# The hidden layer's Gelu in place in PSUM, its rounding on ScalarE, and the batch loop written out

**Profiler page.** One profiled execution on the slowest core, in us unless ns is written; L12 is line 12 of the kernel. 1 busy time (PEld: TensorE's weight loads), 2 busy tenths in 40 slices (PEclk: granted clock), 3 DMA queues, 4 the chain that ended last, 5 costly groups with the idle time before them and its releaser, 6 DMA issues.

```text
span 322.2 us, 6227 instructions
## 1 busy us (share of the span) xinstructions
PE 294.2 (91%) x2126; PEld 283.0 (88%) x2126; DVE 255.5 (79%) x802; ACT 144.0 (45%) x281; POOL 79.8 (25%) x70
## 2 busy tenths in 40 slices
PE   3947969989699999999999999999999999999785
PEld 2736859889599999999999999999999999998775
DVE  2899899999988887897686977977768878536774
ACT  1334252544111729763316377644227396612531
POOL 1490054106261021910010206600010229001020
PEclk9987997999889999999999999999999999999999
DMA  6996060030000001460000015500000002000010
GB/s 194 360 314 235 0 202 4 4 129 2 0 2 0 2 34 34 136 201 1 2 0 3 1 35 163 180 24 0 0 0 0 34 33 67 0 2 1 0 35 33
DMA packets 18350, 19.83 MB, mean 62 GB/s; under 512 B 2708, under 2 KB 17560, under 8 KB 18328
## 3 DMA queue, kind: packets, MB, share of 16 engines
q1 hardware_dynamic: 18328, 19.55, 18.8%
HBM read 17.45 MB, written 2.10 MB: 61 GB/s over the span
## 4 chain that ended last, share of the span: by engine, by line
PE 72%; DVE 18%; issue 6%; ACT 1%; DMA 1%; DVEq 0%; SPq 0%
PE acc L650 19%; PE s_ps L482 18%; PE e_ps L482 14%; PE e_ps L477 11%; PE acc L676 9%; DVE pt_lo L878 2%; DVE cT_lo L878 1%; DVE junk L993 1%; DVE xT_lo L878 1%; PE e_ps L581 1%; DVE tmp L1048 1%; DMA wraw<-in_L_xattn_Wk_dram 1%; DVE qT_lo L873 1%; DVE pt_lo L1103 1%; DVE mbias L1026 1%
## 5 line engine op out<-in xcount | busy, mean ns | idle before, releaser
L650 PE MATMUL acc<-pt_hi,c_hi 128*128 128x256 f32 (+1 forms) x208 | 62.3, 300 | 0.0
L650 PE MATMUL acc<-pt_hi,c_lo 128*128 128x256 f32 (+1 forms) x208 | 58.7, 282 | 0.0
L650 PE MATMUL acc<-pt_lo,c_hi 128*128 128x256 f32 (+1 forms) x208 | 58.7, 282 | 0.0
L482 PE MATMUL s_ps<-cT_hi,qT_hi 128*128 128x400 f32 (+1 forms) x128 | 48.7, 381 | 6.3 <-DVE cmax L928 3.7
L743 ACT ACTIVATE pt_hi<-e_ps 128x512 fp32r<-128x512 f32 (+1 forms) x64 | 31.6, 512 | 35.9 <-PE e_ps L477 35.7
L453 POOL TENSOR_TENSOR xr<-xr,tb 128x256 f32<-128x256 f32 x16 | 13.7, 874 | 130.5 <-DVE xn L984 130.5
L878 DVE TENSOR_TENSOR pt_lo<-e_ps,pt_hi 128x512 fp32r<-128x512 f32 (+1 forms) x64 | 36.7, 585 | 11.3 <-ACT pt_hi L743 9.5
L482 PE MATMUL s_ps<-cT_lo,qT_hi 128*128 128x400 f32 (+1 forms) x128 | 45.4, 355 | 0.0
L482 PE MATMUL s_ps<-cT_hi,qT_lo 128*128 128x400 f32 (+1 forms) x128 | 45.3, 354 | 0.0
L427 POOL TENSOR_TENSOR c_lo<-raw,c_hi 128x1024 fp32r<-128x1024 f32 (+1 forms) x16 | 31.5, 2000 | 37.4 <-ACT c_hi L765 37.4
L928 DVE CUSTOM_DVE_ANT_0 probs<-s_ps,mbias 128x402 f32<-128x402 f32 (+1 forms) x64 | 36.4, 570 | 4.7 <-issue 4.7
(11 more groups left out here) (129 smaller groups left out, 652.6 us busy)
## 6 DMA issues: line engine op xcount, KB each, us to landing
raw<-in_ctx_dram SPq DMA_DIRECT2D x4, 1536.0 KB
mask_i<-in_mask_SxS_ik_dram SPq DMA_DIRECT2D x4, 800.5 KB, 8.6
xl<-in_x_dram SPq DMA_DIRECT2D x4, 512.0 KB, 4.1
xr<-in_x_dram SPq DMA_DIRECT2D x4, 512.0 KB, 4.1
out_dram<-xr SPq DMA_DIRECT2D x8, 256.0 KB, 2.1
w1raw<-in_L_ffn_W_dram SPq DMA_DIRECT2D x1, 1024.0 KB, 9.0
w2raw<-in_L_ffn_W_dram SPq DMA_DIRECT2D x1, 1024.0 KB, 5.0
raw<-in_ctx_dram SPq DMA_DIRECT2D x4, 65.0 KB
```

Of the source, the lines that this page charges most:

```text
L482: ins = nc.tensor.matmul(ps, l, r, start=start and i == 0, stop=stop and i == len(parts) - 1)
L650: ins = nc.tensor.matmul(acc[h][:, d * D:(d + 1) * D], l, r, start=k == 0 and d == 0 and i == 0, stop=k == KT - 1 and d == DC - 1 and i == ...
```

**Timings so far.**

| what | value |
| --- | --- |
| time, median of 3 runs | 325.95 us (325.32 to 326.78) |
| the profiled execution | 324.02 us, span 322.2 us |
| TensorE matmul busy | 294.2 us, 91% of the span |
| VectorE busy | 255.5 us, 79% |
| ScalarE busy | 144.0 us, 45% |
| GpSimd busy | 79.8 us, 25% |
| chain that ended last, by engine | PE 72%, DVE 18%, issue 6% |

**Reference program.**

```python
x = x + tanh(g_xattn) * xattn(layernorm(x), ctx, ctx, mask)
x = x + tanh(g_ffn) * ffn(layernorm(x))

def xattn(Q, K, V):                      # one head of width 256, scale 1 / sqrt(16)
    q = Q @ Wq + bq;  k = K @ Wk + bk;  v = V @ Wv + bv
    p = softmax(where(mask == 0, -1e9, q @ k.T * scale))
    return (p @ v) @ Wo + bo

def ffn(x):                              # ternary(w): -1, 0 or 1 by mean(abs(w))
    h = gelu(x @ ternary(W1).T + b1)     # 512 x 1024 for each batch
    return h @ ternary(W2).T + b2
```

**Modification.** ScalarE writes the Gelu back into the tile's PSUM bank in place of the SBUF tile `hid`, waits for its own two Gelus, and then rounds the whole tile from PSUM into `pt_hi`. VectorE no longer copies; it subtracts `pt_hi` from the tile in PSUM. `hid` goes, and with it ScalarE's wait for one of its four places; its space stays as a region for the weights' preparation. On every engine the loop over the middle batches becomes plain code for each batch, with constants in the place of register values.

```diff
-        self.first = isinstance(b, int) and b == 0
-        self.last = isinstance(b, int) and b == BATCH - 1
+        self.first = b == 0
+        self.last = b == BATCH - 1
...
-        hid, tmp_at = region("hid", [P, 4, TOK], F32)
+        _, tmp_at = region("w2_space", [P, 4, TOK], F32)
...
             def hidden(at, i):
 
+                h, g = divmod(i, 4)
                 name = f"H{i}"
+                ps = e_ps[at.bank(name)]
                 act.wait_ge(e_full, at.use(name) + 1)
-                if i >= 4:
-
-                    act.wait_ge(e_free, at.use(f"H{i - 4}") + 1)
                 for j in range(2):
-                    f = 2 * (i % 4) + j
-                    ins = nc.scalar.activation(hid[:, i % 4, j * D:(j + 1) * D],
-                                               e_ps[at.bank(name)][:, j * D:(j + 1) * D],
+                    f = 2 * g + j
+                    ins = nc.scalar.activation(ps[:, j * D:(j + 1) * D], ps[:, j * D:(j + 1) * D],
                                                ACT.Gelu, bias=b1c[:, f:f + 1])
-                ins.then_inc(e_hi, 1)
+                ins.then_inc(h_gelu, 1)
+
+                act.wait_ge(h_gelu, at.b * 8 + (i + 1))
+                nc.scalar.activation(
+                    pt_hi[:, 2 * g:2 * g + 2, 2 * h * P:2 * (h + 1) * P],
+                    ps[:].rearrange("p (f q) -> p f q", f=2), ACT.Identity).then_inc(e_hi, 1)
...
-            def hidden_parts(at, i):
+            def hidden_low(at, i):
 
                 h, g = divmod(i, 4)
-                src = hid[:, i % 4, :].rearrange("p (f q) -> p f q", f=2)
+                name = f"H{i}"
                 dst = (slice(None), slice(2 * g, 2 * g + 2), slice(2 * h * P, 2 * (h + 1) * P))
-                dve.wait_ge(e_hi, at.hi(f"H{i}") + 1)
-                nc.vector.tensor_copy(pt_hi[dst], src).then_inc(h_hi, 1)
-                dve.wait_ge(h_hi, at.b * 8 + (i + 1))
-                nc.vector.tensor_tensor(pt_lo[dst], src, f32(pt_hi[dst]),
-                                        ALU.subtract).then_inc(e_free, 1)
+                dve.wait_ge(e_hi, at.hi(name) + 1)
+                nc.vector.tensor_tensor(
+                    pt_lo[dst], e_ps[at.bank(name)][:].rearrange("p (f q) -> p f q", f=2),
+                    f32(pt_hi[dst]), ALU.subtract).then_inc(e_free, 1)
...
-            batch(0)
-            with pe.Fori(1, BATCH - 1) as b:
+            for b in range(BATCH):
                 batch(b)
-            batch(BATCH - 1)
```

More of the change, by code:

```diff
@@ L176, in pro_hi @@
     return sum(map(by_act, PRO[:PRO.index(name)]))
[L180 to L183, removed]
 def build(nc, x, ctx_in, mask, g_x, g_f, Wq, bq, Wk, bk, Wv, bv, Wo, bo, W1, b1, W2, b2, out):
@@ L296, in build @@
         tern_minus, tern_sum, tern = sem("tern_minus"), sem("tern_sum"), sem("tern")
-        h_hi, c_hi_ready = sem("h_hi"), sem("c_hi_ready")
+        h_gelu, c_hi_ready = sem("h_gelu"), sem("c_hi_ready")
         wsum_ready, rep_ready = sem("wsum_ready"), sem("rep_ready")
@@ L399, in batch @@
                                  xr[:, 2 * h:2 * h + 2, :]).then_inc(out_stored, 16)
-            batch(0)
-            with sp.Fori(1, BATCH - 1) as b:
+            for b in range(BATCH):
                 batch(b)
-            batch(BATCH - 1)
             sp.wait_ge(out_stored, BATCH * 2 * 16)
@@ L460, in _ @@
                 nc.gpsimd.tensor_copy(c_hi[0:n, k, :], raw[0:n, k, :]).then_inc(c_hi_ready, 1)
-            batch(0)
-            with pool.Fori(1, BATCH - 1) as b:
+            for b in range(BATCH):
                 batch(b)
-            batch(BATCH - 1)
         @block.tensor
@@ L469, in begin @@
             def begin(count, name, bank):
-                if isinstance(count, int) and count < EB:
+                if count < EB:
                     return e_ps[bank]
@@ L488, in scores @@
                 t, c = divmod(n, NCH)
-                if not (isinstance(b, int) and b == 0 and n < SB):
+                if b > 0 or n >= SB:
                     pe.wait_ge(s_masked, b * NS + (n - SB + 1))
@@ L493, in scores @@
                     g = min((CEND[c] - 1) // 512, 3)
-                    if isinstance(b, int) and b == 0:
+                    if b == 0:
                         pe.wait_ge(e_free, max(PRO.index(f"C{2 * g + 1}"), PRO.index("Q1")) + 1)
@@ L845, in _ @@
                     nc.scalar.activation(tg[:], graw[:], ACT.Tanh).then_inc(gate_ready, 1)
-            batch(0)
-            with act.Fori(1, BATCH - 1) as b:
+            for b in range(BATCH):
                 batch(b)
-            batch(BATCH - 1)
         @block.vector
         def _(dve):
-            step = {"base": 0, "n": 0}
+            step = {"n": 0}
             def link(ins):
@@ L859, in link @@
                 ins.then_inc(dve_step, 1)
-                dve.wait_ge(dve_step, step["base"] + step["n"])
+                dve.wait_ge(dve_step, step["n"])
             def pin(i):
@@ L1096, in _ @@
                         replicate(1, bvc)
-            pro_steps = step["n"]
             def attention_low(b, h):
@@ L1133, in step_of @@
                 elif kind == "H":
-                    hidden_parts(at, i)
+                    hidden_low(at, i)
                 elif kind == "O":
@@ L1158, in second_ln, with batch @@
                 return [begin, middle, rest]
-            def batch(b, base):
+            def batch(b):
                 at = Batch(b)
-                step["base"], step["n"] = base, 0
                 ln = {} if at.last else dict(zip(LN_AT, (
@@ L1215, in batch @@
                             piece()
[L1216 to L1222, removed]
+            for b in range(BATCH):
+                batch(b)
 _INS = ['x', 'ctx_1024', 'mask_SxS2_ik0', 'g_xattn', 'g_ffn', 'L0_xattn_Wq', 'L0_xattn_bq',
```

**Effect.** New time over old: 1.0065, so slower.

The changed kernel took 327.24 us (median of 20 runs, 326.41 to 328.43), the kernel before 325.23 us (20 runs beside them, 322.93 to 327.54). The ratio is 1.0065, 95% interval 1.0042 to 1.0088: slower by 2.1 us by the ratio, 2.0 between the medians. The execution profiled took 327.74 us, a span of 325.8 us. The executions of one kernel differ by the clock that TensorE was granted: of 28 of the kernel before, taken beside the experiments, 16 had a mean granted clock of 0.979 or more and took 323.2 to 324.7 us, and the other 12 had 0.974 or less and took 325.4 us or more.

The account below looks back on a forecast made before the run. TensorE was taken to bound the kernel where the change acts. Three batch changes +3.0 us, the last burst +0.8 and the last batch's end -1.7 summed to +2.1 us, 328.0 us, range 325.4 to 330.0.

Parts of the forecast that it names:

- the rounding pass on ScalarE in the four bursts: H4 to H7 of each batch: a tile costs ScalarE about 1.4 to 1.5 us, F7 waits, about +0.8 us a burst.
- TensorE is the bound in the middle batches: Middle batches: TensorE is busy 67.79 of 68.10 us, so time freed on VectorE or ScalarE buys almost nothing.
- The late exponentials: Batch changes: ScalarE reaches the next batch's exponentials some 2 us later, using up the score stage's slack, about +0.2 us.
- Writing out the middle batches: Loop over the middle batches as plain code: gives nothing, as TensorE has no gap there to close.
- The gain at the end of the last batch: Last batch, H1 to H3: with VectorE's copies gone from the chain, H4 starts about 1.7 us earlier.
- The rival that a Gelu into PSUM would be much shorter: Bursts: Gelu of about 0.3 us keeps ScalarE near TensorE's pace, only the end's gain remains, 324.2 us; faster given 0.12.

**Why the prediction was right in its sum and wrong in some terms.**

The forecast was 328.0 us, 2.1 us slower; the kernel became 2.1 us slower (327.24 us against 325.23, ratio 1.0065, 1.0042 to 1.0088).

**Main cause: the rounding pass on ScalarE in the four bursts, 0.8 us each.** In the tail of each batch TensorE makes the hidden tiles H4 to H7 back to back, 0.96 us a tile, and the second product F4 to F7 follows at once. With two Gelus a tile ScalarE needed 0.93 us and kept up. With the rounding it needs 1.33 us, and the Gelus have to end before the rounding starts. F7 then waits for H7's low part: from the start of H4 to the end of F7 it is 8.43 us, 7.63 before. With H4 to H7 alone put back on the old path the second batch's burst took 7.63 us again and the kernel 323.68 us, 0.9959 of the kernel before (0.9927 to 0.999). The prediction had said about 0.8 us for a burst, from ScalarE's old times for a Gelu and for a rounding: the mechanism and the sum of it were right. The exact size was in part luck. It had priced a tile at 1.4 to 1.5 us, and so F7's wait at 0.77 us, where the wait measured 0.53; but F7's eight matmuls, behind a wait, then took 1.22 us in place of 0.95, which the prediction had left at its old length. The two errors offset each other.

**TensorE is the bound in the middle batches, so VectorE's saving buys nothing there.** Right: VectorE's busy time fell from 255.5 to 241.6 us, and a middle batch grew from 68.1 to 68.8 us.

**The late exponentials: 0.2 us for each batch change forecast, nearly nothing found.** The forecast was that ScalarE's later arrival at the exponentials would use up the slack of the next score stage. ScalarE did reach the table load 1.7 us later, counted from the burst's start (6.45 us behind it in place of 4.73). But the score stage behind it had the slack: from the first to the last score piece ahead of the context product it took 10.14 us (127.55 to 137.69) in the changed kernel, and 10.07 us (127.41 to 137.48) with the old path and the loop written out. The whole middle batch grew from 67.95 us in that kernel to 68.76, which is the burst's 0.80 and nothing beside. This step failed: it put a price on slack that was not used up.

**Writing out the middle batches: nothing forecast, some tenths of a microsecond found.** The prediction read from TensorE's 67.79 us of 68.10 that it had no gap to close. That view hid two score pieces in each middle batch stretched from 1.09 to as much as 1.34 us behind late work on VectorE, which had waited 0.7 and 0.8 us for the next x; in the loop that load's issue ended 1.69 and 1.00 us behind the store, written out 0.51 and 0.74 us. With the loop alone written out the middle batches were 67.95 and 67.96 us long instead of 68.11 and 68.23; the time, 0.9973 of the kernel before (0.9945 to 1.0001), agrees but does not prove it, and the path by way of the load is argued from the waits.

**The gain at the end of the last batch: 1.7 us forecast, about half of that got in the traces.** There VectorE's copies and subtractions of H1 to H3 were the chain, and the copies did go. From the second layernorm's first transposed part to H4 the old path took 15.07 us (loop alone written out) and the new one 14.29 us (changed kernel) when the low clock fell into the stretch, 14.28 us (kernel before) and 12.77 us (changed kernel, with unused matmuls that kept TensorE busy) at the full one. So the work saved is worth 1.5 us at the full clock, close to the forecast, but the changed kernel's trace ran at the 1.2 GHz level there: F1 to F3 took 4.53 us. TensorE had waited for the layernorm with no matmul issued from 306.60 to 308.75. With 16 unused matmuls put into that gap the granted clock stayed at 1.00, the three steps took 3.00 us, and the kernel took 325.97 us, 1.003 of the kernel before (1.0004 to 1.0055). The step that failed is that taking the copies off VectorE lets H4 start 1.7 us earlier: it took the matmuls of F1 to F3, which stand ahead of H4, at one speed. "The default state is throttled, and activity releases the throttle", says the Trainium skill, page "TensorE: Matmul & The Clock Gate", section "What's actually happening". The run with the unused matmuls agrees, 1.00 with them and 0.50 in the middle of the stretch without; but the profiled execution of the kernel before kept 1.00 behind a gap nearly as long, so not every such gap brings the clock down.

**The rival that a Gelu into PSUM would be much shorter**, about 0.3 us, and leave only the gain at the end, did not come: 447 ns against 474 ns into SBUF (mean of 64 each). The Trainium skill, page "ScalarE: Activation LUTs", section "Step-by-step: what each stage is for", calls PSUM the lower-latency port for what ScalarE writes. The trace agrees in direction, by 27 ns an instruction, far from what the bursts would have needed.

Put together: four bursts +3.2 us, the loop -0.4 us, the last batch -0.8 us at the low clock make +2.0 us, and the runs say +2.1 us. The forecast's terms were +3.0 (three bursts with their late exponentials), +0.8 and -1.7. The total was right partly by luck: the exponentials' 0.6 us did not come, the loop gave 0.4 us that was not counted, and against these two stands a gain that came out 0.9 us smaller. The last batch's term is the least sure. It compares two traces at the low clock, and the executions of either kernel differ in that: a mean granted clock of 0.976 or less was found in 12 of 28 executions before and in 14 of 20 after, so a part of the 2.1 us may be that the clock fell more often, which no run separates. The spans of the two profiled executions differ by more, 3.6 us: the one before had the full clock at the end, so that the stretch up to H4 was as long before as after (14.28 and 14.29 us), and the rows behind the prologue come some 0.65 us later in the one after. For the latter no cause was sought; with the unused matmuls added, which changes nothing up to there, these rows came 0.5 us earlier again, so most of it may vary from execution to execution.

**What to carry to other kernels.**

Compare engines by their time for one unit of work in the densest stretch, not over the span: ScalarE was 45% busy, and a pass of half a microsecond still cost 0.8 us in each of four bursts where it had been at 0.93 us a tile against TensorE's 0.96. Moving work from an engine that is off the path to another pays only where the first one is the chain, here H1 to H3 of the last batch, and it can be done for some tiles alone: with H4 to H7 left on the old path, and the loop written out, the kernel took 0.9959 of the time before. A "busy" share near 100% doesn't say that nothing waits: look also for instructions or groups that are longer in one place than their like elsewhere.

**What the runs showed of the hardware.**

After a gap of 2.15 us between issued matmuls (306.60 to 308.75) TensorE was granted 0.50 of the clock from about 1.2 us after the restart, and from 309.97 to 313.35 its matmuls stood 0.21 us apart in place of 0.12; with the gap filled by unused matmuls the clock stayed at 1.00. With the loop alone written out, and with H4 to H7 put back on the old path, the clock fell as well, behind gaps of 2.01 and 2.16 us. The trace of the kernel before passed nearly the same gap (303.81 to 305.83) at 1.00. So a gap of this size may or may not lower the clock, and what decides it was not tried.

A group of eight matmuls that came first behind a wait took 1.21 to 1.24 us in the chain of waits, where one that followed others took 0.95, with the clock at 1.00 both times.

A Gelu of 128 x 256 float32 from PSUM took 447 ns when it wrote PSUM and 472 ns when it wrote SBUF, side by side in the kernel that did both.
